# Attention values in plain fp32 with two heads side by side in the array, and GpSimd held back while x is normalised

## The edit

The values and the probabilities of both key blocks are multiplied in plain fp32, with only the 64 value columns as weights. The first head of a pair writes partitions 0 to 63 of the bank and the second head partitions 64 to 127, both in the bank's first 256 columns. GpSimd adds the two key blocks of the probabilities in place of making a low part, and two matmuls with 64 columns of ones sum that over the keys into the bank's other 256 columns. The steps of the reciprocal and the normalised result thereby become 128x256 operations, and the last one is a single operation for both heads. The second Exp of key block 0 and the low part of the values are gone. Apart from this, GpSimd waits after each half's rstd until VectorE has written that half's four normalised blocks.

```diff
@@ -100,12 +98,9 @@
         q_lo = sb("q_lo", [C, QP, 2 * S], F32R)
 
         n_a = 2 * HP * S
-        v_full = sb("v_full", [P, 2, JB - len(SPLIT), H, P])
-        v_hi = sb("v_hi", [P, 2, len(SPLIT), H, P], F32R)
-        v_lo = sb("v_lo", [P, 2, len(SPLIT), INNER], F32R)
-
-        p_hi = sb("p_hi", [P, 2, len(SPLIT), 2 * S], F32R)
-        p_lo = sb("p_lo", [P, 2, len(SPLIT), 2 * S], F32R)
+        v_sb = sb("v_sb", [P, 2, JB, INNER])
+        ones_v = sb("ones_v", [P, DH])
+        p_sum = sb("p_sum", [P, 2, 2 * S])
         probs = sb("probs", [P, 2, JB, 2 * S])
         a_place = sb("a_place", [P, n_a])
         ctx_t = a_place[0:C, 0:B * J]
...
@@ -365,6 +356,8 @@
                     .then_inc(s["rstd_ready"], 1)
                 pool.wait_ge(s["rstd_ready"], g + 1)
 
+                pool.wait_ge(s["xn_ready"], 4 * (g + 1))
+
             def row_of_ones(b):
 
                 if b >= QB:
...
@@ -390,11 +383,8 @@
 
             ctx_low(0)
 
-            heads = "p a b h n -> p (a b h) n"
-            pool.memset(v_full[:, :, :, :, :].rearrange(heads)[:, :, DH:P], 1.0).then_inc(s["v_ones"], 1)
+            pool.memset(ones_v[:, :], 1.0).then_inc(s["v_ones"], 1)
             pool.wait_ge(s["v_ones"], 1)
-            pool.memset(v_hi[:, :, :, :, :].rearrange(heads)[:, :, DH:P].bitcast(F32), 1.0).then_inc(s["v_ones"], 1)
-            pool.wait_ge(s["v_ones"], 2)
             row_of_ones(1)
             ctx_low(1)
             pool.memset(pad[:, 0:2 * D], 0.0).then_inc(s["pads_made"], 1)
...
@@ -439,15 +429,14 @@
                 then_wait(pool.memset(c_x[:, :].bitcast(F32), 0.0))
                 consts.append(made[0])
 
-            def keep_p_lo(n):
+            def add_key_blocks(n):
 
                 if n >= 2:
                     pool.wait_ge(s["pv_ready"], n - 1)
-                for i, jb in enumerate(SPLIT):
-                    pool.wait_ge(s["exp_done"], exps_of(n, jb))
-                    pool.tensor_tensor(p_lo[:, n % 2, i, :], probs[:, n % 2, jb, :], p_hi[:, n % 2, i, :], ALU.subtract)\
-                        .then_inc(s["p_lo_kept"], 1)
-                    pool.wait_ge(s["p_lo_kept"], n * len(SPLIT) + i + 1)
+                pool.wait_ge(s["exp_done"], exps_of(n, JB - 1))
+                pool.tensor_tensor(p_sum[:, n % 2, :], probs[:, n % 2, 0, :], probs[:, n % 2, 1, :], ALU.add)\
+                    .then_inc(s["p_summed"], 1)
+                pool.wait_ge(s["p_summed"], n + 1)
 
             def norm(b):
 
...
@@ -561,13 +550,9 @@
 
             def keep_v(b, jb):
                 filled(act, "values", b, jb)
-                if b == 0 and jb == 0:
-                    act.wait_ge(s["v_ones"], 2)
                 if b >= 2:
                     act.wait_ge(s["pv_ready"], (b - 1) * HP)
-                act.activation((v_hi if jb in SPLIT else v_full)[:, b % 2, at_v(jb), :, 0:DH],
-                               bank_misc[:, :].rearrange("p (h d) -> p h d", d=DH), ACT.Copy)\
-                   .then_inc(s["v_hi_kept" if jb in SPLIT else "misc_emptied"], 1)
+                act.activation(v_sb[:, b % 2, jb, :], bank_misc[:, :], ACT.Copy).then_inc(s["misc_emptied"], 1)
 
             def keep_max(b, half):
                 filled(act, "max", b, half)
...
@@ -591,21 +576,19 @@
                         for what, *which in between:
                             keep[what](*which)
                     act.wait_ge(s["s2_ready"], i + 1)
-                    to = [probs[:, n % 2, jb, :]] + ([p_hi[:, n % 2, SPLIT.index(jb), :]] if jb in SPLIT else [])
-                    for dst in to:
-                        act.activation(dst, bank_s2[i % 2][:, :], ACT.Exp,
-                                       bias=mask_bias[:, b * JB + jb:b * JB + jb + 1]).then_inc(s["exp_done"], 1)
+                    act.activation(probs[:, n % 2, jb, :], bank_s2[i % 2][:, :], ACT.Exp,
+                                   bias=mask_bias[:, b * JB + jb:b * JB + jb + 1]).then_inc(s["exp_done"], 1)
 
             def guess(n):
 
                 act.wait_ge(s["pv_ready"], n + 1)
                 if n >= 1:
                     act.wait_ge(s["r0_done"], n)
-                act.activation(r_ln[DH:P, :], bank_pv[n % 2][DH:P, :], ACT.Ln).then_inc(s["ln_done"], 1)
+                act.activation(r_ln[:, :], bank_pv[n % 2][:, S:2 * S], ACT.Ln).then_inc(s["ln_done"], 1)
                 act.wait_ge(s["ln_done"], n + 1)
                 if n >= 1:
                     act.wait_ge(s["newton"], 2 * n)
-                act.activation(r0[DH:P, :], r_ln[DH:P, :], ACT.Exp, scale=-1.0).then_inc(s["r0_done"], 1)
+                act.activation(r0[:, :], r_ln[:, :], ACT.Exp, scale=-1.0).then_inc(s["r0_done"], 1)
 
             keep = {"x": keep_later_x, "values": keep_v, "max": keep_max, "xnT": keep_xnT}
             for t in range(-LEAD, PAIRS):
...
@@ -762,14 +745,12 @@
                 dve.wait_ge(s["r0_done"], n + 1)
                 if n == 0:
                     dve.wait_ge(s["ctx_lo_kept"], 2)
-                dve.tensor_tensor(r_t[DH:P, :], bk[DH:P, :], r0[DH:P, :], ALU.mult).then_inc(s["newton"], 1)
+                dve.tensor_tensor(r_t[:, :], bk[:, S:2 * S], r0[:, :], ALU.mult).then_inc(s["newton"], 1)
                 dve.wait_ge(s["newton"], 2 * n + 1)
-                dve.scalar_tensor_tensor(out=r_u[:, :], in0=r_t[DH:P, :], scalar=2.0, in1=r0[DH:P, :],
+                dve.scalar_tensor_tensor(out=r_u[:, :], in0=r_t[:, :], scalar=2.0, in1=r0[:, :],
                                          op0=ALU.subtract, op1=ALU.mult).then_inc(s["newton"], 1)
                 dve.wait_ge(s["newton"], 2 * n + 2)
-                for k in range(2):
-                    dve.tensor_tensor(attnT[DH * k:DH * (k + 1), b % 2, hp, :], bk[0:DH, k * S:(k + 1) * S],
-                                      r_u[:, k * S:(k + 1) * S], ALU.mult).then_inc(s["norm_done"], 1)
+                dve.tensor_tensor(attnT[:, b % 2, hp, :], bk[:, 0:S], r_u[:, :], ALU.mult).then_inc(s["norm_done"], 1)
 
             def residual(b):
 
...
@@ -864,16 +845,7 @@
                 dve.scalar_tensor_tensor(out=others[:, :, :], in0=b1T[:, :, None].broadcast_to([P, E * FC, E]), scalar=0.0,
                                          in1=others[:, :, :], op0=ALU.max, op1=ALU.mult).then_inc(s["others_ready"], 1)
 
-            def keep_v_lo(b, jb):
-                if jb in SPLIT:
-                    dve.wait_ge(s["v_hi_kept"], b * len(SPLIT) + SPLIT.index(jb) + 1)
-                    if b >= 2:
-                        dve.wait_ge(s["pv_ready"], (b - 1) * HP)
-                    dve.tensor_tensor(v_lo[:, b % 2, SPLIT.index(jb), :].rearrange("p (h d) -> p h d", d=DH),
-                                      bank_misc[:, :].rearrange("p (h d) -> p h d", d=DH), v_hi[:, b % 2, at_v(jb), :, 0:DH],
-                                      ALU.subtract).then_inc(s["misc_emptied"], 1)
-
-            take = {"values": keep_v_lo, "x": keep_later_x, "project": residual, "logits": route, "rank": place}
+            take = {"x": keep_later_x, "project": residual, "logits": route, "rank": place}
             for t in range(-LEAD, PAIRS):
                 if t == -2:
 
...
@@ -1134,32 +1106,27 @@
 
             def attend(n):
                 b, hp = divmod(n, HP)
-                pe.wait_ge(s["exp_done"], NX * (n + 1))
+                pe.wait_ge(s["exp_done"], JB * (n + 1))
                 if n >= 2:
-                    pe.wait_ge(s["norm_done"], 2 * (n - 1))
+                    pe.wait_ge(s["norm_done"], n - 1)
                 if hp == 0:
                     emptied(pe, "values", b, JB - 1)
-                pe.wait_ge(s["p_lo_kept"], (n + 1) * len(SPLIT))
+                if n == 0:
+                    pe.wait_ge(s["v_ones"], 1)
+                dst = bank_pv[n % 2]
+                for jb in range(JB):
+                    for k in range(2):
+                        h = 2 * hp + k
+                        pe.matmul(dst[DH * k:DH * (k + 1), 0:S], v_sb[:, b % 2, jb, h * DH:(h + 1) * DH],
+                                  probs[:, n % 2, jb, k * S:(k + 1) * S], start=(jb == 0), stop=(jb == JB - 1))
+                pe.wait_ge(s["p_summed"], n + 1)
                 for k in range(2):
-                    h, cols = 2 * hp + k, slice(k * S, (k + 1) * S)
-                    dst = bank_pv[n % 2]
-                    for jb in range(JB):
-                        first, last_one = jb == 0, jb == JB - 1
-                        if jb in SPLIT:
-                            i = SPLIT.index(jb)
-                            pe.matmul(dst[:, cols], v_hi[:, b % 2, at_v(jb), h, :], p_hi[:, n % 2, i, cols],
-                                      start=first, stop=False)
-                            pe.matmul(dst[0:DH, cols], v_lo[:, b % 2, i, h * DH:(h + 1) * DH], p_hi[:, n % 2, i, cols],
-                                      start=False, stop=False)
-                            mm = pe.matmul(dst[:, cols], v_hi[:, b % 2, at_v(jb), h, :], p_lo[:, n % 2, i, cols],
```

(26 more changed lines are left out.)

## The computation

```python
# x: (4, 256, 128); ctx: (4, 256, 96); mask: (4, 256)
def xattn(x, context, mask, W_q, W_k, W_v, W_o, b_o):
    q = (x @ W_q).reshape(b, n, HEADS, DIM_HEAD)
    k = (context @ W_k).reshape(b, j, HEADS, DIM_HEAD)
    v = (context @ W_v).reshape(b, j, HEADS, DIM_HEAD)
    sim = jnp.einsum('bihd,bjhd->bhij', q, k) * scale
    sim = jnp.where(mask[:, None, None, :], sim, max_neg)
    attn = jax.nn.softmax(sim, axis=-1)
    out = jnp.einsum('bhij,bjhd->bihd', attn, v).reshape(b, n, INNER)
    return out @ W_o + b_o

def ffn(x, W1, b1, W2, b2, Wr, br):
    indices = jnp.argmax(jax.nn.softmax(x @ Wr + br, axis=-1), axis=-1)
    for i in range(num_experts):
        xi = x * (indices == i)[..., None]
        out = out + (jax.nn.relu(xi @ W1[i] + b1[i]) @ W2[i] + b2[i])
    return out

x = x + jnp.tanh(g_xattn[0]) * xattn(_layernorm(x), ctx, mask, ...)
x = x + jnp.tanh(g_ffn[0]) * ffn(_layernorm(x), ...)
```

## Baseline

| what | value |
|---|---|
| time, median of 3 runs | 172.34 us |
| span of the profiled execution | 171.8 us |
| TensorE busy | 151.9 us (88%), 971 matmuls |
| VectorE busy | 115.9 us (67%) |
| ScalarE busy | 93.3 us (54%) |
| GpSimd busy | 72.4 us (42%) |
| chain that ended last | PE 61%, DVE 23%, DMA 6%, issue 4%, POOL 3% |
| Exp of a 128x512 block (ScalarE) | 32 of 688 ns and 16 of 680 ns |
| Ln and Exp for the reciprocal (ScalarE, 64x512) | 593 and 627 ns, 16 each |
| Newton step (VectorE, 64x512) | 694 and 926 ns, 16 each |
| normalised result (VectorE, 64x256) | 417 ns, 32 of them |
| low part of the probabilities (GpSimd, 128x512) | 1334 ns, 16 of them |

### Profiler output for the unedited kernel

One profiled execution on the slowest core, in us unless ns is written; L12 is line 12 of the kernel. 1 busy time (PEld: TensorE's weight loads), 2 busy tenths in 40 slices (PEclk: granted clock), 3 DMA queues, 4 the chain that ended last, 5 costly groups with the idle time before them and its releaser, 6 DMA issues.

```text
span 171.8 us, 3106 instructions
## 1 busy us (share of the span) xinstructions
PE 151.9 (88%) x971; PEld 129.6 (75%) x971; DVE 115.9 (67%) x272; ACT 93.3 (54%) x207; POOL 72.4 (42%) x85
## 2 busy tenths in 40 slices
PE   6559999599999999999999897996896999999960
PEld 6438788388889988899877786784565988889950
DVE  0785898975898989989999798995840333333210
ACT  2215959344979769794677847421004565555620
POOL 4460788726484522232164323604700244333451
PEclk9965999957999999999999999999789999999998
DMA  4930101950784929489285700100225443000000
GB/s 131 236 83 0 46 5 37 293 132 0 248 215 162 273 61 309 125 199 282 43 273 156 243 3 4 61 2 0 96 51 153 119 126 89 20 24 30 13 0 0
DMA packets 20675, 18.65 MB, mean 109 GB/s; under 512 B 2708, under 2 KB 18816, under 8 KB 20660
## 3 DMA queue, kind: packets, MB, share of 16 engines
q1 hardware_dynamic: 18180, 16.09, 34.1%
q0 software_dynamic: 864, 1.58, 2.8%
q10 hardware_dynamic: 1616, 0.79, 1.9%
HBM read 8.10 MB, written 10.59 MB: 109 GB/s over the span
## 4 chain that ended last, share of the span: by engine, by line
PE 61%; DVE 23%; DMA 6%; issue 4%; POOL 3%; ACT 0%; ACTq 0%; POOLq 0%
PE bank_pv L1157 6%; PE bank_q L1317 4%; PE bank_misc L1317 4%; DVE rows L707 4%; PE bank_s L1301 4%; PE bank_pv L1301 4%; DVE maxima L754 4%; PE bank_s L1100 4%; PE bank_s L1132 3%; PE bank_s L1130 3%; PE bank_s L1131 3%; DVE r_u L767 3%; DMA x_sb<-in_x_dram 2%; DMA routed<-rows,slot 2%; PE bank_pv L1150 2%
## 5 line engine op out<-in xcount | busy, mean ns | idle before, releaser
L448 POOL TENSOR_TENSOR p_lo<-probs,p_hi 128x512 fp32r<-128x512 f32 x16 | 21.4, 1334 | 35.3 <-ACT p_hi L596 35.1
L596 ACT ACTIVATE probs<-bank_s,mask_bias 128x512 f32<-128x512 f32 x32 | 22.0, 688 | 7.3 <-PE bank_s L1132 7.0
L754 DVE TENSOR_REDUCE maxima<-bank_s 128x2 f32<-128x512 f32 x32 | 20.4, 678 | 1.3 <-PE bank_s L1100 1.2
L1157 PE MATMUL bank_pv<-probs,v_full 128*128 128x256 f32 x64 | 19.5, 387 | 0.0
L646 ACT ACTIVATE xsT<-bank_s 128x128 f32<-128x128 f32 x15 | 4.1, 277 | 23.0 <-PE bank_s L1291 23.0
L767 DVE SCALAR_TENSOR_TENSOR r_u<-r_t,r 64x512 f32<-64x512 f32 x16 | 14.8, 926 | 0.5
L507 POOL DMA_INDIRECT out_dram<-a_place,probs x7 | 6.9, 981 | 19.3 <-DVE a_place L995 19.3
L1100 PE MATMUL bank_s<-ctx_mask,q_hi 97*128 97x256 f32 x64 | 13.1, 322 | 2.2 <-DVE maxima L754 2.1
L1130 PE MATMUL bank_s<-q_hi,ctx_hi 97*128 97x512 f32 x32 | 14.1, 441 | 0.0
L771 DVE TENSOR_TENSOR a_place<-bank_pv,r_u 64x256 f32<-64x256 f32 x32 | 13.3, 417 | 1.0
L1150 PE MATMUL bank_pv<-p_hi,v_hi 128*128 128x256 f32 x32 | 12.7, 396 | 1.1 <-issue 1.1
(11 more groups left out here) (227 smaller groups left out, 399.7 us busy)
## 6 DMA issues: line engine op xcount, KB each, us to landing
routed<-pad SPq DMA_DIRECT2D x13, 642.5 KB, 6.7
w_sb<-in_L_ffn_W_dram SPq DMA_DIRECT2D x4, 768.0 KB, 8.0
rows<-routed SPq DMA_DIRECT2D x8, 128.5 KB, 2.1
w_sb<-in_L_ffn_W_dram SPq DMA_DIRECT2D x2, 512.0 KB, 4.7
probs<-routed SPq DMA_DIRECT2D x6, 128.5 KB, 2.2
x_sb<-in_x_dram SPq DMA_DIRECT2D x2, 256.0 KB, 5.3
ctx_sb<-in_ctx_dram ACTq DMA_DIRECT2D x1, 384.0 KB, 7.8
wq_sb<-in_L_xattn_W_q_dram ACTq DMA_DIRECT2D x1, 256.0 KB, 3.4
```

The source lines that it names most:

```text
L448: pool.tensor_tensor(p_lo[:, n % 2, i, :], probs[:, n % 2, jb, :], p_hi[:, n % 2, i, :], ALU.subtract)\
L596: act.activation(dst, bank_s2[i % 2][:, :], ACT.Exp, bias=mask_bias[:, b * JB + jb:b * JB + jb + 1]).then_inc(s["exp_done"], 1)
L754: dve.tensor_reduce(maxima[:, b, 2 * hp:2 * hp + 2, ib], bank_s1[n % 2][:, :].rearrange("p (h j) -> p h j", h=2), AX.X, ALU.max)\
L1157: mm = pe.matmul(dst[:, cols], v_full[:, b % 2, at_v(jb), h, :], probs[:, n % 2, jb, cols], start=first, stop=last_one)
```

## Expected

It took VectorE to bind at the opening and TensorE once the pairs run. 172.3 - 2.9 - 3 - 6.4 - 1, with the gain taken down by 2 us, gave 161 us, between 156 and 167.

## Timing with the edit

Change in run time: -4.2%.

The changed kernel takes 164.15 us (median of 4 runs, 163.61 to 164.86) against 172.22 us for the kernel before beside it. The ratio is 0.9577, 95% interval 0.9469 to 0.9686. It is faster, by 8.1 us by the medians; the two profiled executions are 9.0 us apart (spans 171.8 and 162.8 us). Some executions of a kernel come out slower than the rest whatever the kernel, and the ratios here leave those out, so that a ratio can differ from the quotient of the two medians beside it.

A forecast was written before the change was run, and what follows sets the result against it.

The forecast's parts named there:

- The opening: Normalising of x at the start: with GpSimd resting, 3.92 us becomes about 1 us, everything behind starts some 2.9 us sooner.
- The second half of x: Near 30 us, same pattern: 2 us of TensorE's wait for row maxima and 1 us of clock come back.
- Attend: Steady pairs: 1.38 us for ten passes becomes 0.8 to 1.0 us, about 0.4 us in each of 16 pairs, 6.4 us.
- The overlap of the column halves: In attend: neighbouring heads share a slot, so twelve passes leave about seven or eight slots of 0.115 us.
- way to a slower end: Halves don't overlap, half/full array changes drain TensorE: 16 attends cost 0.6 us more each, clock falls, 174 us; slower 0.03.
- VectorE's and ScalarE's relief: Per pair ScalarE loses an Exp of 0.68 us and VectorE about 1.1 us, so neither becomes the new bound.
- The last pair: End of the last pair: the shorter normalising chain ends about 1 us earlier.
- the 2 us that it had taken off: Allowance in the total: the expected gain taken down by 2 us because not all of the overlap will be had.

## Afterwards

### Why the prediction was right about the time and wrong about where it came from

**The main cause** is that GpSimd's operations no longer stretch VectorE's where others wait for VectorE: while x is normalised, and in the last pairs. A wait that holds GpSimd back while x is normalised (the hold, below), added alone to the kernel before, took it from 171.73 to 166.95 us (ratio 0.9737). A second wait, which lets GpSimd make the low part of the probabilities only behind VectorE's Newton step, took it to 164.4 us (ratio 0.9629), with no operation shortened and attend (TensorE's step of values and sums) as it was; the whole change took 164.15 us (ratio 0.9577). The rewritten values part by itself has a ratio of 0.9993 to the kernel before.

**The opening, predicted at 2.9 us, right in mechanism, near in size.** The four normalising operations fell from 3.92 to 1.11 us. The first queries moved by only 2.2 us (15.57 to 13.41 us) in the trace of the changed kernel, where the granted clock was at half from 8.6 to 12.9 us and the turning of the four blocks took 1.11 us. In the changed kernel with VectorE's work added, whose opening is the same, the turning took 0.66 us and the queries started at 12.33 us. With GpSimd held for the first half of x alone the queries started at 12.04 us, the kernel stood 3.57 us ahead at the second attend, and it took 169.9 us, ratio 0.9854.

**The second half of x, predicted at 3 us, right.** Its four operations fell from 3.51 to 1.11 us. With both halves held and nothing else changed the wait of 2.1 us for the row maxima was gone, and TensorE's granted clock, which had been 0.5 and 0.7 of full in the two slices of 4.3 us behind that wait, part of them at 1.2 GHz, was at full there. The kernel with both halves held started its second attend another 3.56 us sooner (31.83 us) than the one with the first half held (35.39 us). In the changed kernel 0.8 us of the wait stayed, and the second attend started at 33.29 us: the sum over the key blocks comes ahead of GpSimd's rstd of the second half and waits for a later Exp, so that VectorE waited 1.39 us for this rstd and not 0.25 us. The values part thus took back some of what the hold gave, which the prediction had no term for.

The Trainium skill, page "SBUF — State Buffer", section "SBUF: two separate sides", says that VectorE and GpSimd share a port pair under an exclusive lock, which whoever starts first holds for its whole instruction; it names a VectorE operation with two SBUF inputs against a GpSimd operation that reads SBUF as one such case. The traces agree for the Newton step's second operation, which has two such inputs: its 0.69 us became 1.78 us when it started 0.04 us behind a GpSimd operation of 1.28 us, and where VectorE started 0.14 us ahead it kept 0.69 us and GpSimd took 1.69 us in place of 1.28 us. Full blocking would make 1.93 and 1.83 us, so about 0.15 us of each overlapped.

**Attend, predicted to give 0.4 us per pair and 6.4 us in all: this step failed.** The overlap of the column halves, which it rested on, is there. The price was wrong: the prediction took 0.115 us for every pass, but a record of plain fp32 over the whole array takes 0.43 / 2 = 0.215 us in the chain that ended last. The timeline's starts, from which the prediction had 1.38 us for the ten records of attend, hide part of this: they have the maxima step behind that attend at 55.18 us where the chain has it at 55.53 us, and attend itself at 53.80 and 53.96 us. Before, attend is six float32r passes of 0.12 us and two fp32 matmuls of 0.43 us, 1.57 us by the chain. After it, twelve fp32 records in two halves are 6 x 0.215 = 1.29 us, and 1.01 + 0.43 = 1.44 us was measured. The maxima step behind attend, with its weights over the whole array again, takes 0.67 us in place of 0.48 us. Together the two steps went from 1.57 + 0.48 = 2.05 to 1.44 + 0.67 = 2.11 us: TensorE lost 0.06 us per pair. The prediction's way to a slower end, that each change between half and full array costs time and each attend 0.6 us more, is thus real in kind but smaller: 0.15 us going in (1.44 - 1.29) and 0.19 us coming out (0.67 - 0.48), and the maxima step took the same 0.67 us behind an attend in bfloat16.

The Trainium skill, page "TensorEngine Tiling (Array Packing)", sections "Tiling Modes" and "Key Properties", says that tiles work in parallel and that a change of the tiling mode drains TensorE. The trace fits both, with four fp32 records of the sums in 0.43 us and with these 0.15 and 0.19 us.

**VectorE's and ScalarE's relief, priced at nothing by itself: right for their lengths.** In the changed kernel, two VectorE operations more per pair cost about 1 us (165.22 us), and this through a new collision; ScalarE's Exp and Ln done twice cost nothing (163.49 us), and neither did the reciprocal's steps at their old lengths (163.38 us). But the prediction took VectorE's work as a sum of lengths and missed what the values part did to its collisions. GpSimd's sum waits for the second key block's Exp and so, from 84 us on, starts behind the Newton step where the low part had started ahead of it. In the pairs behind the second project, where the queries run out and TensorE has less to do per pair, VectorE's late result then no longer holds up attend and the turning of the second layer's input. Of the chain that ended last VectorE had 17.9 us between 78 and 112 us before and nothing in the same stage after. Two Newton operations of the changed kernel ahead of that were still stretched (1.25 and 1.24 us at 74.16 and 80.33 us), and the chain didn't pass through them. From the second project to the closing products the traces give 33.08 - 29.67 = 3.4 us. By the medians it is 2.8 us with the hold (166.95 to 164.15 us), and without it the ratio of 0.9993 shows no gain, which stays unexplained. The low part made later, all lengths as before, gave 33.27 - 30.71 = 2.56 us on that stretch; what gave the rest stays open.

**The last pair, predicted to end 1 us earlier: nothing of it.** From the last attend to the closing products it took 2.25 us before and 1.96 us after, and the shorter normalising is hidden behind the closing products that TensorE has to do in any case.

**The sum** came out near, 161 us for 164.15 us and inside the range, partly by luck: a gain of 6.4 us that did not exist was partly made up by collisions that the sum had not priced, and by the 2 us that it had taken off. Right total, wrong share: the sum gave the values part 6.4 + 1 - 2 = 5.4 us, and it brought 2.8 us with the hold and none that the times show without it.

### What to carry to other kernels

Look in a profile for operations of one shape and line whose minimum and maximum differ twofold or more (0.69 and 1.78 us here), and see which operation of GpSimd starts just ahead of them; a wait that puts GpSimd's operation behind the one that others wait for can cost nothing and bring as much as a rewrite. Price a matmul by its type and by the chain's steps, not by the starts of its records. Pack narrow matmuls of different column halves for their shared time, but count the price of going into the split array and back, which here, at 0.34 us, ate the whole of the 1.57 - 1.29 = 0.28 us that attend would have gained.

### What the runs showed of the hardware beyond what was expected

A GpSimd memset, which reads nothing, stretched VectorE's normalising too: two operations that ran beside it took 1.72 and 1.91 us where one alone took 0.34 us, and all four took 3.51 us beside the memset and a subtraction, and 1.12 us with GpSimd held, in one and the same execution. Going to 64-column weights and back cost about 0.15 and 0.19 us by the chain. The order of matmuls in the two column halves made no difference (eight records in 1.01 and 1.02 us). Fewer weight columns alone made a matmul no cheaper: 0.12 us in float32r with 64 as with 128 of them, 0.115 us per plain fp32 record with 8 and 0.112 us with 128. And a plain fp32 matmul with 128 weight columns took 0.43 us where a float32r one with the same 256 columns took 0.12 us.
